# Edge attributes supplied as tiles of columns, with eleven edge products ahead of the loop

## The diff under test

The host hands the edge attributes over in another order: in each tile, the 128 partitions are now features (four groups of 128 along the free axis), and the 128 columns of a group are edges, so that a tile is loaded already turned. `turn_ea` and its two banks of PSUM are gone; the split into high and low parts reads the loaded tile in SBUF, and a slot of the ring of four is free for the next load once the low part is taken. The first product starts when one half of its weights is split and turns the tables of edge lists between its second and third group of matmuls. Eleven products in place of ten stand ahead of the loop; ScalarE scales the first two tiles of x before it copies the product of tile 9; VectorE makes `dinv_dst` before the low parts of tiles 10 and 11.

```diff
@@
...
     RP = 4
-    PRE = 10
+    PRE = 11
     LATE = 4
...
         run = g.node_x[:, 0:R, :].rearrange("p r (k e) -> p r k e", k=K)
-        ea_rows = g.node_x[:, R:2 * R, :]
+        ea_cols = g.node_x[:, R:2 * R, :].rearrange("p r (k e) -> p r k e", k=K)
         x_rows = g.node_sum
@@
...
         ps = g.ps
-        ps_ea, ps_x, ps_back, ps_r = ps[0:2], ps[2:4], ps[4:6], ps[6:8]
+        ps_x, ps_back, ps_r = ps[2:4], ps[4:6], ps[6:8]
@@
...
         x_in = g.x_in = [sem(f"x_rows_and_dinv_in{s}") for s in range(R)]
-        scaled_ok, ea_t, x_t = sem("rows_scaled"), sem("ea_transposed"), sem("x_transposed")
+        scaled_ok, x_t = sem("rows_scaled"), sem("x_transposed")
         ea_hi_ok, ea_lo_ok, scan_ok, back_ok = (sem(n) for n in ("ea_high", "ea_low", "rows_summed", "sums_turned"))
@@
...
+        def ea_tile(s):
+            return g.node_x[:, R + s, :]
+
         def ahead(j):
@@
...
             if t < ET:
-                wait(sp, ea_t, t - R + 1)
-                sp.dma_start(ea_rows[:, t % R, :], g.ea[t * P:(t + 1) * P, :]).then_inc(ea_in[t % R], 16)
+                wait(sp, ea_lo_ok, t - R + 1)
+                sp.dma_start(ea_tile(t % R), g.ea[t * P:(t + 1) * P, :]).then_inc(ea_in[t % R], 16)
@@
...
         store_part(7)
+        load_ea(14)
         store_part(8)
         store_part(9)
+        load_ea(15)
+        store_part(10)
         for t in ahead(0):
-            if t + R > 13:
+            if t + R > 15:
                 load_ea(t + R)
@@
...
         def high(t):
-            act.wait_ge(ea_t, t + 1)
+            act.wait_ge(ea_in[t % R], 16 * (t // R + 1))
             wait(act, r_mm, t - R + 1)
-            nc.scalar.copy(ea_hi[:, t % R, :, :], by_k(ps_ea[t % 2][:])).then_inc(ea_hi_ok, 1)
+            nc.scalar.copy(ea_hi[:, t % R, :, :], ea_cols[:, t % R, :, :]).then_inc(ea_hi_ok, 1)
@@
...
             g.load_half(act, g.w_half(g.over_lo, i), i).then_inc(w_in[(0, NW - 1)[i]], 16)
-            act.dma_start(ea_rows[:, i, :], g.ea[i * P:(i + 1) * P, :]).then_inc(ea_in[i], 16)
+            act.dma_start(ea_tile(i), g.ea[i * P:(i + 1) * P, :]).then_inc(ea_in[i], 16)
         act.wait_ge(const_ok, EPSILON)
...
         weights_high(0)
+        high(0)
         weights_high(1)
-        for t in range(4):
+        for t in range(1, 4):
             high(t)
@@
...
         high(10)
-        part_rows(9)
+        high(11)
         scale_rows(0)
         scale_rows(1)
+        part_rows(9)
+        part_rows(10)
         for t in ahead(0):
-            if t > 10:
+            if t > 11:
                 high(t)
@@
...
     def tensor_program(pe):
-        def turn_ea(t):
-            pe.wait_ge(ea_in[t % R], 16 * (t // R + 1))
-            wait(pe, ea_lo_ok, t - 1)
-            for k in range(K):
-                tr = pe.transpose(ps_ea[t % 2][:, k * P:(k + 1) * P], ea_rows[:, t % R, k * P:(k + 1) * P], g.ident[:])
-            tr.then_inc(ea_t, 1)
+        def turn_tables():
+            pe.wait_ge(index_step, FLOATS)
+            for i in range(4):
+                tr = pe.transpose(ps_x[1][:, i * ET:(i + 1) * ET], ix.flat_f[:, i, :], g.ident[0:ET, 0:ET])
+            tr.then_inc(index_step, 1)
...
             if t == 0:
-                pe.wait_ge(w_lo_ok, 2)
+                pe.wait_ge(w_lo_ok, 1)
             pe.wait_ge(ea_lo_ok, t + 1)
...
             for k in range(K):
+                if t == 0 and k == 2:
+                    turn_tables()
+                    pe.wait_ge(w_lo_ok, 2)
                 mm = g.product(pe, ps_r[t % 2][:], [h[:, t % R, k, :] for h in (ea_hi, ea_lo)],
@@
...
         pe.matmul(ps_x[0][0:1, 0:1], ix.worse_row[:], g.ones[0:ET, 0:1], start=True, stop=True).then_inc(flag_step, 1)
-        turn_ea(0)
-        turn_ea(1)
-        turn_ea(2)
-        turn_ea(3)
         edge_part(0)
-        pe.wait_ge(index_step, FLOATS)
-        for i in range(4):
-            tr = pe.transpose(ps_x[1][:, i * ET:(i + 1) * ET], ix.flat_f[:, i, :], g.ident[0:ET, 0:ET])
-        tr.then_inc(index_step, 1)
-        turn_ea(4)
-        turn_ea(5)
         edge_part(1)
...
         edge_part(3)
-        turn_ea(6)
         edge_part(4)
@@
...
             pe.transpose(ps_back[1][0:1, i * P:i * P + ET], count[:, i, P - 1:P], g.ident[0:ET, 0:ET]).then_inc(deg_step, 1)
-        turn_ea(7)
         edge_part(5)
...
         pe.transpose(ps_back[0][0:ET, 0:1], carried[:, 0:ET], g.ident[0:1, 0:1]).then_inc(deg_step, 1)
-        turn_ea(8)
         edge_part(6)
...
         pe.transpose(ps_back[1][:, 0:ET], count[:, 0, :], g.ident[0:ET, 0:ET]).then_inc(deg_step, 1)
-        turn_ea(9)
         edge_part(7)
...
         edge_part(9)
-        turn_ea(10)
-        for t in ahead(0):
-            if t > 10:
-                turn_ea(t)
+        edge_part(10)
         pe.wait_ge(deg_step, DEGREES)
@@
...
                 turn_back(2 * j - 1)
-                turn_ea(third)
                 edge_part(second)
-                turn_ea(fourth)
                 edge_part(third)
...
             turn_x(2 * j + 1)
-            for t in next_one:
-                turn_ea(t)
             for t in one:
...
                 turn_back(2 * j - 2)
-            for t in next_two:
-                turn_ea(t)
             for t in two:
@@
...
             dve.wait_ge(ea_hi_ok, t + 1)
-            v.tensor_tensor(ea_lo[:, t % R, :, :], by_k(ps_ea[t % 2][:]), ea_hi[:, t % R, :, :].bitcast(F32), ALU.subtract).then_inc(ea_lo_ok, 1)
+            v.tensor_tensor(ea_lo[:, t % R, :, :], ea_cols[:, t % R, :, :], ea_hi[:, t % R, :, :].bitcast(F32), ALU.subtract).then_inc(ea_lo_ok, 1)
@@
...
         weights_low(0)
+        low(0)
         weights_low(1)
-        for t in range(4):
-            low(t)
+        low(1)
         dve.wait_ge(flat_in, 64)
...
         v.tensor_tensor(ix.same[:, 0:P], ix.flat_s[:, 0, :], ix.flat_s[:, 3, :], ALU.is_equal).then_inc(start_ok, 1)
+        low(2)
+        low(3)
         cols_s, low_bits, high_bits = ix.cols_s, ix.low, ix.high
@@
...
         low(9)
-        low(10)
-        for t in ahead(0):
-            if t > 10:
-                low(t)
         dve.wait_ge(deg_step, ROOTS)
@@
...
         v.tensor_tensor(dinv_dst[:], y, half, ALU.mult).then_inc(deg_step, 1)
+        low(10)
+        low(11)
+        for t in ahead(0):
+            if t > 11:
+                low(t)
@@
...
         "eid_in": np.arange(EP + P, dtype=np.int32).reshape(EP + P, 1),
-        "ea": padded(a["edge_attr_512"], EP),
+        "ea": padded(a["edge_attr_512"], EP).reshape(ET, P, K, P).transpose(0, 3, 2, 1).reshape(EP, D),
         "weights": np.concatenate([wr[2 * D:], a["L0_gnn_W"], wr[:D], wr[D:2 * D], a["L1_gnn_Wq"].T,
```

## The program it belongs to

```python
x = _layernorm(x + gcn(x, W, b, edge_index))
x = _layernorm(x + attention(x, edge_attr_512, src, dst, ...))

def gcn(X, W, b, edge_index):
    ...
    norm = dinv[src] * dinv[dst]
    H = X @ W
    msgs = H[src] * norm[:, None]
    out = segment_sum(msgs, dst) + b
    return where(out >= 0, out, 0.01 * out)

def attention(node_feat, edge_feat, src, dst, ...):
    x_cat = concatenate([node_feat[src], node_feat[dst], edge_feat], axis=-1)
    r = x_cat @ Wr.T + br
    ...
```

## Where the time went without the edit

| | before |
|---|---|
| median of 3 executions | 1384.74 us (1380.56 to 1385.34) |
| profiled execution | 1380.18 us |
| its span | 1378.4 us |
| TensorE (PE) busy over the span | 1309.1 us, 95% |
| VectorE (DVE) / ScalarE (ACT) / GpSimd (POOL) busy | 79% / 46% / 60% |
| granted TensorE clock, mean | 0.98 |
| DMA moved over the span | 257.97 MB, mean 187 GB/s |

### Its profile

The page is one execution under the profiler, slowest core; times in us unless marked ns, Lnnn a source line. Parts: engine busy times, 40 slices in busy tenths (PEclk is TensorE's granted clock), DMA queues, the critical chain, the costliest instruction groups (busy, mean ns, idle before and its releaser), DMA issues. The chain is left out here.

```text
span 1378.4 us, 21971 instructions
## 1 busy us (share of the span) xinstructions
PE 1309.1 (95%) x6585; PEld 1056.1 (77%) x6585; DVE 1090.2 (79%) x2038; ACT 633.4 (46%) x1186; POOL 826.6 (60%) x762
## 2 busy tenths in 40 slices
PE   7899999999999799999999999999999999859997
PEld 6777878888888688888888888888888888634443
DVE  6577648999998327788888888888888888868787
ACT  3577637777777213233333223333233322247786
POOL 3566436776766544555566666656666666467785
PEclk9999999999999899999999999999999999879999
DMA  8798766777775513444443443444444445569855
GB/s 269 258 366 294 259 224 216 242 244 240 242 240 200 183 47 108 139 138 139 138 133 119 125 121 123 128 128 129 127 133 129 135 138 187 195 245 350 272 196 185
DMA packets 128302, 257.97 MB, mean 187 GB/s; under 512 B 21459, under 2 KB 21907, under 8 KB 128114
## 3 DMA queue, kind: packets, MB, share of 16 engines
q1 hardware_dynamic: 97490, 175.31, 38.0%
q0 software_dynamic: 29920, 80.38, 19.6%
q10 hardware_dynamic: 832, 1.57, 0.3%
HBM read 197.18 MB, written 73.60 MB: 196 GB/s over the span
## 5 line engine op out<-in xcount | busy, mean ns | idle before, releaser
L207 PE MATMUL ps<-w_lo,w_hi 128*128 128x512 f32 (+2 forms) x1140 | 414.8, 364 | 6.3 <-DVE w_lo L1456 3.5
L208 PE MATMUL ps<-w_hi,w_lo 128*128 128x512 f32 (+2 forms) x1140 | 409.5, 359 | 0.0
L209 PE MATMUL ps<-w_hi 128*128 128x512 f32 (+2 forms) x1140 | 409.3, 359 | 0.0
L207 PEld LDWEIGHTS ps<-w_lo,w_hi 128*128 128x128 f32 x1140 | 216.4, 190 | 38.8 <-DVE w_lo L1456 5.1
L209 PEld LDWEIGHTS ps<-w_hi 128*128 128x128 f32 x1140 | 216.1, 190 | 32.0
L208 PEld LDWEIGHTS ps<-w_hi,w_lo 128*128 128x128 f32 x1140 | 216.6, 190 | 29.8
L1240 POOL TENSOR_TENSOR acc_x<-acc_x,node_rows 128x512 f32<-128x512 f32 x72 | 115.6, 1605 | 79.1 <-DMA node_rows<-x_table 74.9
L906 POOL TENSOR_TENSOR node_y<-node_z,node_x 128x512 f32<-128x512 f32 x79 | 102.8, 1302 | 72.2 <-DVE node_agg L999 41.5
L207 PE MATMUL ps<-w_lo,agg_hi 128*128 128x512 f32 x316 | 132.0, 418 | 1.5 <-DVE agg_lo L970 1.5
L209 PE MATMUL ps<-w_hi,agg_hi 128*128 128x512 f32 x316 | 125.1, 396 | 0.0
L208 PE MATMUL ps<-w_hi,agg_lo 128*128 128x512 f32 x316 | 124.6, 394 | 0.0
(11 more groups left out here) (262 smaller groups left out, 2935.5 us busy)
## 6 DMA issues: line engine op xcount, KB each, us to landing
node_x<-in_x SPq DMA_DIRECT2D x79, 256.0 KB, 3.9
x_table<-node_x SPq DMA_DIRECT2D x79, 256.0 KB, 2.1
node_rows<-x_table SPq DMA_DIRECT2D x79, 256.0 KB, 8.2
coef_all<-coef_table SPq DMA_DIRECT2D x38, 512.0 KB, 6.5
edge_part<-part SPq DMA_DIRECT2D x40, 256.0 KB, 4.2
out_dram<-rows_over_w_lo SPq DMA_DIRECT2D x40, 256.0 KB, 2.8
node_x<-in_ea SPq DMA_DIRECT2D x38, 256.0 KB, 5.0
msg_table<-dst_rows_and_msg SPq DMA_DIRECT2D x38, 256.0 KB, 4.8
```

The lines of the kernel that those rows point to most:

```text
L207: pe.matmul(to, left[0], right[1], start=first, stop=False, skip_group_check=onto)
L208: pe.matmul(to, left[1], right[0], start=False, stop=False, skip_group_check=onto)
L209: return pe.matmul(to, left[0], right[0], start=False, stop=last, skip_group_check=onto)
```

## Timing with the edit

New time over old: 1.0032, so close to no change.

| | before | after |
|---|---|---|
| median of the executions | 1379.82 us (34; 1375.15 to 1385.55) | 1384.07 us (34; 1379.86 to 1393.33) |
| ratio to before | | 1.0032, 95% interval 1.002 to 1.0044 |
| profiled execution, its span | 1380.18 us, 1378.4 us | 1381.23 us, 1379.5 us |
| TensorE busy over the span | 1309.1 us | 1297.5 us |

The kernel is slower by 0.3%, some 4 us, with 160 matmuls fewer and 11.6 us less busy time of TensorE. (The median of three that was known before, 1384.74 us, lay high; against 34 runs the forecast of 14 us less would have been 1366 us.) The profiled execution after is one of the shorter ones, 1.1 us above before in its span, so its rows show less than the median's loss.

What follows compares the result with a forecast made beforehand. TensorE was taken as busiest in the prologue, the DMA engines just behind. Savings of 3.8, 1.9, 2.5 and 10.1 us made 18.3; less 4 for transfers, some 14 us off 1384.7 gave 1370.5 us, range 1361 to 1380.

Steps and rivals of the forecast that it cites:

- The start: Prologue: first product at about 8.8 us in place of 12.57, 3.8 us saved; tables and dinv earlier too.
- the idle 1.87 us ahead of the loop's first turn: End of prologue: ScalarE scales x before copying tile 9's product, removing the first turn's wait of 1.9 us.
- 3.8 + 1.9 + 2.5 - 2.85: Prologue: earlier first product, removed wait for x, seven turns of edge attributes gone, less the eleventh product moved in.
- The loop: Loop and tail: 29 turns of edge attributes leave TensorE, 10.1 us, less 4 us for transfers.
- The way to a slower kernel: SyncE queue: load waiting for VectorE's low part starves products and tables some 20 us; about 1392 us; slower by over 0.5%, chance 0.04.
- The 4 us taken off for full DMA engines: Loop: half runs at full DMA share, where shorter TensorE steps become waits for transfers; 4 of 10.1 us deducted.
- the later stages: After the loop: they start as much earlier and keep their length; no further gain counted.

Runs made afterwards that it cites:

- the four other kernels without turns of edge attributes: The changed kernel with loads three tiles ahead (1372.12 us), loads at the end of the step (1372.93), ScalarE's weights before sums (1375.68), or three ahead plus weights before sums (1369.67).
- the five others: The four other kernels without turns of edge attributes, and the kernel before with only the new wait for low parts (1389.31 us).

## Looking back

### Why the prediction was wrong

The prediction was 14 us less; measured was 4 us more. The work that the change was meant to take off TensorE is gone (160 matmuls and 11.6 us of busy time), but a wait that came with it costs 9 to 12 us, and part of the rest did not come either.

The cause: in each step of the loop the load of the next edge attributes stands at the head of SyncE's queue, ahead of the weights and of the stores of products and sums. Its slot used to be free when TensorE had turned the tile; now it is free only when VectorE has taken the low part, behind ScalarE's high part and a scan. SyncE stood there 63.0 us between 45 and 182 us, and what stood behind it left in a burst: 13 of 40 stores of sums left late, by 11.9 us together (1.4 us before), and the others close behind 512 KB of weights, a median of 1.1 us and not 3.6 us. ScalarE, with two tiles for sums, then waited 24.0 us for stored sums (4.9 before), the split of weights and the scans stood behind it, and TensorE waited 19.8 us for scans (8.9 before). With the loads one tile less ahead, so that the slot was free in time, the kernel took 1372.12 us; with only their place in the queue moved behind the stores, 1372.93 us; the changed kernel took 1384.07 us. Held against the kernel before on the same chip, these are 7.2 and 5.7 us less and 4.3 us more. And the old kernel with this wait and nothing else of the change took 1389.31 us against 1379.36 us. So the wait costs some 9 to 12 us from either side.

The Trainium skill, in "DMA: Bandwidth & Descriptors", section "Anatomy of one DMA — SWDGE (gpsimd) path", says that DMA engines do not wait on semaphores: a wait is held by the issuing sequencer before it dispatches. The traces agree: all of the 63.0 us are SyncE's own, and the engines went on moving data, 309 GB/s between 80 and 100 us.

Point by point:

- The start was right. The first product was put at 8.8 us and came at 9.02, and the idle 1.87 us ahead of the loop's first turn went. The loop was to begin 3.8 + 1.9 + 2.5 - 2.85 = 5.4 us earlier, with one product more done, and began 4.20 us earlier (46.24 for 50.44 us). The difference is within what executions differ by: the four other kernels without turns of edge attributes, which differ from this one ahead of the loop in one load at most, began it between 44.12 and 45.45 us. The executions differ in when TensorE becomes fast. At first its matmuls of 512 columns start 0.43 us apart, as they do later under a granted clock of 0.53 (87 to 92 us), so this is the 1.2 GHz level; then they start 0.23 us apart. The fast rate began at 16.5 us in the profiled executions of both kernels, but between 12.3 and 14.4 us in the five others.
- The loop was the step that failed. The prediction counted 10.1 us for the 29 turns of edge attributes that leave the loop and its tail, less 4 for full DMA engines, and nothing for the new condition of the load. From the first turn of x to the node stage the forecast comes to 143.2 - 2.85 - 10.1 + 4 = 134.2 us; it took 146.1 us. Of the 12 us between the two, the loads' place in the queue gives back 8.5 us in the profiled executions (146.1 to 137.6 us with the loads three tiles ahead).
- The way to a slower kernel was named, and priced at 4%: a slot held until the low part is taken, with the load in order before everything else on the queue. Its place was wrong: the prediction thought of the long table work ahead of the loop, but that part became faster; the harm is in the loop, in 18 waits of TensorE for scans of at most 2.2 us each. The rows for it were at hand. In the kernel before the queue already stood 67.8 us for products and 10.6 us for the turns of edge attributes, with ScalarE's sums waiting for 4.9 us of stores: a chain with little slack, in which a later condition at the head of the queue moves what stands behind it. I counted what the change takes off TensorE and asked of the new wait only whether its own load comes in time.
- The 4 us taken off for full DMA engines were neither borne out nor refuted. In the changed kernel the engines were not full: 309 GB/s at a share of 0.90 between 80 and 100 us. With the loads three tiles ahead they were, with 372 GB/s at 1.01, and the loop took 137.6 us, 3.4 more than the forecast of 134.2, in which the 4 us are counted. That remainder was not taken apart; TensorE's waits for scans (13.7 us there, 8.9 before) and the full DMA engines are both candidates.
- The prediction had the later stages start as much earlier and keep their length, which is not quite so. The products ended 2.6 us earlier (last start 188.99 for 191.58 us) but the node stage began 1.3 us earlier, since it waits for gathered sums. Where the edge stage starts, its first gather waits for a store of the node stage to land; the gap on TensorE there was 5.84 us before and 7.87 us after, 7.4 to 8.0 us in the four other kernels without turns of edge attributes, and 5.69 us in the old kernel with the new wait. So these 2 us come with the change and not with the wait; why is open.
- Even with the wait mended, the change gives 6 to 7 us and not 14. The 3.4 us of the loop and the 2 us ahead of the edge stage are the larger part of that difference.
- A second loss stands beside the first: after TensorE had idled 2.15 and 1.46 us for scans, the granted clock was down towards its lower level, 1.2 GHz: 0.57 over 84 to 92 us, and 0.83 over 80 to 100 us, where it had been 1.00 before. A window of 8 us at 0.57 is some 3.4 us of full clock lost if TensorE is busy throughout; the one product that lies mostly in it took 4.93 us in place of 2.85. No run separates this from the waits themselves, and a single wait of 2.34 us in the kernel before left the clock at 1.00. In the Trainium skill, "TensorE: Matmul & The Clock Gate", section "Wait — 56ns, not 53.3ns?", matmuls of 512 columns start 426.7 ns apart when cold and 215.7 ns when warm; the trace has 0.43 and 0.23 us, and so agrees about the first and is a little above the second.

### What to carry to other kernels

SyncE's queue issued in program order in all these traces, so a wait was paid by what stood behind it. When a change makes a buffer come free later, look at what stands behind its refill in the queue, not only at whether the refill is still in time; put the load behind the stores, or a slot less ahead. Here that place was worth 10 to 12 us, about as much as the 11.6 us of busy time that the change takes off TensorE.

Look for the ring with the fewest slots on the same queue (here two tiles of sums): stores that land late come back through it.

### What the runs showed that was not expected

- The windows give a granted clock of 1.00 for 0 to 20 us in both kernels, while the matmuls up to 16.5 us start 0.43 us apart, about twice the later 0.23 us. At the start of this kernel the distance of the starts tells the rate, and the clock column doesn't. When the fast rate begins differs between executions by up to 4 us (12.3 to 16.5 us), and the start of the loop moves with it.
- The same wait cost 63.0 us of queue time at the head of the step and 0.6 us at its end, and some 10 us of the kernel's time lie between the two (1384.07 and 1372.93 us, of which 1.2 us are the difference between the medians of the kernel before, 1379.82 and 1378.58 us).
- The idle time of the queue in all does not tell the kernels apart: 93.3 us before, 91.9 us in the changed kernel, 90.2 us with the loads three ahead, which is 12 us faster than the changed one. What differs is what the queue waits for and what stands behind it.
- The changed kernel scatters more: 1379.86 to 1393.33 us over 34 runs, against 1375.15 to 1385.55 us of the kernel before.
